# Four layers on 8 cores: hand-overs by tile or unit, reordered projections, zeroing on ScalarE, and a new order of turns

### What does this kernel compute?

```python
# layer 0: keep the better half of the channels of a sample, scale them
score = mean(x, axis=rows); key = r ** (1/score); sel = key >= median
x = x * (sel & (u < 0.9)) * (sum(score) / sum(score[sel]))
# layer 1: modulated norm, attention over the 64 rows, residual, norm again
h   = gamma * ln(x) + beta                     # gamma, beta from the condition
q, k, v = h @ Wqkv.T + bqkv
h1  = x + (softmax(q @ k.T) / 16 @ v) @ Wp.T + bp
x   = h1 + gamma * ln(h1) + beta
# layer 2: linear attention
q = softmax(ln(x) @ Wq + bq, axis=head_dim); k = softmax(ln(x) @ Wk + bk, axis=rows)
y = q @ (k.T @ v)                               # 16 x 16 context of each head
x = x + cond * (silu(ln(y) * (1 + scale) + shift) @ out_W + out_b)
# layer 3: graph attention to 20 neighbours, twice (d = 0, 1)
sf = [x, cond if row != 0] @ W_self.T + b_self
out = sf + sum_d softmax(mask_d(q_d @ k_d.T / 4) + label_d) @ (sf[:20] per head @ Wout_d) + bout_d
x = x + relu(out)
```

### What does the change do?

The zeroing of `vbd` and `vbd3` goes from GpSimd to ScalarE, as a new stream i there. GpSimd adds `bp` to x1 only after the first norm's output is done, and adds `bias1_row` to h1 ahead of the second norm's scale, not behind it. In layer 1 K is projected ahead of Q, `kbd` is built in two tiles, and the second energies come after the first transposes. In layer 2 the context is masked by tile, y is made and divided by tile in two banks, and silu's product is made by half. In layer 3 the projections Q of both directions come ahead of the values, ScalarE moves both Q ahead of the values, and the affinities are made by unit. All four orders of turns are new.

```diff
# ORDER: the strings of act, pool, pe and dve are all replaced
...
 # GpSimd, clear()
-                    pool.memset(vbd[g][:], 0.0).then_inc(s["vbd_zeroed", g], 1)
-                    pool.memset(vbd3[g][:], 0.0).then_inc(s["slots_cleared"], 1)
                     pool.memset(z3[g][:], 0.0).then_inc(s["zeros"], 1)
...
 # GpSimd, group(g)
-                pool.wait_ge(*done("l1_x", g))
+                pool.wait_ge(*done("n1_z", g))
                 pool.tensor_tensor(x1b[g][:], x1[g][:], bc(ROW("L1bp"), 1, TG), ALU.add).then_inc(s["l1_xb", g], 1)
-                yield
-                norm_scale("n1b")
                 yield
                 pool.wait_ge(*done("l1_h1", g))
                 pool.wait_ge(s["p_rows"], 32)
                 pool.tensor_tensor(h1b[g][:], h1[g][:], bias1_row[:, ts], ALU.add).then_inc(s["l1_hb", g], 1)
                 yield
+                norm_scale("n1b")
+                yield
                 norm_scale("n2")
                 yield
-                pool.wait_ge(*done("l1_x2", g))
+                pool.wait_ge(*done("n2_z", g))
...
 # ScalarE, new stream "i"
+            def clear():
+                for tile, cleared in ((vbd, "vbd_zeroed"), (vbd3, "slots_cleared")):
+                    for g in G:
+                        yield
+                        act.wait_ge(s["ones_set"], 2)
+                        whole = tile[g].rearrange(...)
+                        act.activation(whole, neg_half[:, 0:1].to_broadcast([P, 2176 if tile is vbd3 else 1088]), ACT.Copy, scale=0.0).then_inc(s[cleared, g], 1)
...
 # ScalarE, layer 3: q3t of d = 0 and 1 (was behind vbd3)
+                for d, bk_ in enumerate((D_, A_)):
+                    act.wait_ge(*done(f"l3_q{d}", g))
+                    ...
+                    yield
                 act.wait_ge(*done("l3_v", g))
-                act.wait_ge(s["slots_filled"], 2)
+                act.wait_ge(s["slots_filled", g], 1)
...
 # TensorE, layer 1
+                project_t(C_, "L1k", lambda k: ht[g][:, k], GR).then_inc(s["l1_k", g], 1)
+                yield
                 project_t(B_, "L1q", lambda k: ht[g][:, k], GR).then_inc(s["l1_q", g], 1)
-                yield
-                project_t(C_, "L1k", lambda k: ht[g][:, k], GR).then_inc(s["l1_k", g], 1)
...
-                    if u == 1:
+                    if u == 0:
                         yield
                         energies(1)
...
 # TensorE, layer 2: context in banks C and D, y of tile t in bank A or B
-                pe.wait_ge(*done("l2_ctxs1", g))
-                for t in range(TG):
+                for t in range(TG):
+                    yield
+                    if t == 0:
+                        pe.wait_ge(*done("l2_eq", g))
+                    pe.wait_ge(*done(f"l2_ctxs{t}", g))
...
+                    i.then_inc(s[f"l2_y{t}", g], 1)
...
 # TensorE, layer 3: k, q0, q1, affinities(0), values(), affinities(1), then the units
+                def affinities(u):
+                    t, d = u // 2, u % 2
+                    if t == 0:
+                        pe.wait_ge(*done("l3_kbd1", g))
+                        pe.wait_ge(*done(f"l3_qt{d}", g))
+                    if u > 0:
+                        pe.wait_ge(s["l3_z", g], u)
+                    for c in range(KC): ...            # 16 matmuls of one unit, was 32 of a tile
                     i.then_inc(s["l3_aff", g], 1)
...
+                affinities(0); yield; values(); yield; affinities(1)
                 for u in range(4):
                     yield
                     turn3(u)
-                    if u == 1:
+                    if u < 2:
                         yield
-                        affinities(1)
+                        affinities(u + 2)
                     yield
                     weigh3(u)
...
 # VectorE: kbd by tile, ctxs0/1 by tile, yr0/1 by tile, s0/1 by half
-                dve.tensor_tensor(yrow[g][:]..., heads(D_), bc(qrec[g][:], 2, D), ALU.mult).then_inc(s["l2_yr", g], 1)
+                for t in range(TG):
+                    yield
+                    dve.wait_ge(*done(f"l2_y{t}", g))
+                    dve.tensor_tensor(heads(yrow[g][:, t]), heads((A_, B_)[t][:, 0:C]), ..., ALU.mult).then_inc(s[f"l2_yr{t}", g], 1)
+                    dve.wait_ge(*done(f"l2_yr{t}", g))
+                    i = dve.bn_stats(stats[g][:, t, :], yrow[g][:, t])
...
-                    dve.wait_ge(s["l3_aff", g], t + 1)
+                    dve.wait_ge(s["l3_aff", g], u + 1)
```

More of the change, by code:

```diff
@@ L44 @@
 ORDER = {
[L45 to L48, removed]
+    "act": "ippaiia01i0100101000110a0011011a11000aa0001101011100110100001001101101111010a1a1",
+    "pool": "ia0i1i1a00a0a0011a001101i1011001000i11011011",
+    "pe": "pqppqqpapqqpqpqa0a1011a000110000100100a101011aa0111110a0000001001101101101010010a1010010a01001101a1110001011111100111",
+    "dve": "ppqapqpqpqpqa01010101j01000011a1000101010j111010j01aa10000a1000000110011101110110110j101001011100001111101011",
 }
@@ L54 @@
     "select_vectors": "p_key p_gt0 p_gt1 p_stat p_mask",
-    "l1_products": "l1_zt l1_q l1_k l1_v l1_ot l1_wp",
-    "l2_products": "l2_zt l2_k l2_q l2_v l2_ekt l2_eqt l2_ctx l2_y l2_yt l2_o",
-    "l3_products": "l3_xt l3_sfp l3_st l3_k l3_q0 l3_v l3_q1",
+    "l1_products": "l1_zt l1_k l1_q l1_v l1_ot l1_wp",
+    "l2_products": "l2_zt l2_k l2_q l2_v l2_ekt l2_eqt l2_ctx l2_y0 l2_y1 l2_yt l2_o",
+    "l3_products": "l3_xt l3_sfp l3_st l3_k l3_q0 l3_q1 l3_v",
     "l1_moved": "l1_h l1_qt l1_vbd l1_ots",
     "l2_moved": "l2_xn l2_kt l2_ke l2_qe l2_ek l2_eq l2_h l2_e0 l2_e1",
[L60 to L63, removed]
+    "l3_moved": "l3_xts l3_sft l3_qt0 l3_qt1 l3_vbd",
+    "l1_vectors": "l1_x l1_hv l1_kbd0 l1_kbd1 l1_h1 l1_a l1_x2",
+    "l2_vectors": "l2_kmax l2_qb l2_qmax l2_vs l2_ksum l2_krec l2_qsum l2_qrec l2_ctxs0 l2_ctxs1 l2_yr0 l2_yr1 l2_hv l2_s0 l2_s1 l2_og l2_x3",
+    "l3_vectors": "l3_nz l3_sf l3_kbd0 l3_kbd1",
     "pool_sums": "l1_xb l1_hb l2_xb l2_ksub l2_qsub l3_qn l3_qb l3_sfb",
@@ L219, in build @@
         names = """held ld_small ld_ident ld_const ld_mask ld_fw ld_w0 ld_w1 ld_w2 ld_row ld_side ld_cond ld_adj
-        zeros ones_set slots_cleared slots_filled side_own adj_own
+        zeros ones_set side_own adj_own
         p_cmax p_ln p_exp p_sil p_siderow p_turned p_qrow p_gaint p_gains p_kept p_rows p_bout p_outb p_q0b p_aw p_cn p_vb p_tm""".split()
-        unit_names += ["select_own", "pool_norm_own", "vbd_zeroed", "vbd_ready"]
+        unit_names += ["select_own", "pool_norm_own", "vbd_zeroed", "vbd_ready", "slots_cleared", "slots_filled"]
         s = {n: sem(n) for n in names}
@@ L286, in clear @@
                 for g in G:
-                    pool.memset(vbd[g][:], 0.0).then_inc(s["vbd_zeroed", g], 1)
-                    pool.memset(vbd3[g][:], 0.0).then_inc(s["slots_cleared"], 1)
                     pool.memset(z3[g][:], 0.0).then_inc(s["zeros"], 1)
-                pool.wait_ge(s["ld_small"], 16)
                 for g in G:
+                    yield
+                    pool.wait_ge(s["ld_small"], 16)
                     pool.wait_ge(s["vbd_zeroed", g], 1)
@@ L294, in clear @@
                                        ALU.mult).then_inc(s["vbd_ready", g], 1)
-                pool.wait_ge(s["slots_cleared"], 2)
                 for g in G:
+                    yield
+                    pool.wait_ge(s["slots_cleared", g], 1)
                     slots = vbd3[g][:].rearrange("p b d q h e -> p (b d q) h e")
-                    pool.tensor_copy(slots[:, :, :, D], bc(mask_q, 1, GB * 2 * HQ)).then_inc(s["slots_filled"], 1)
+                    pool.tensor_copy(slots[:, :, :, D], bc(mask_q, 1, GB * 2 * HQ)).then_inc(s["slots_filled", g], 1)
             def side_work():
@@ L384, in select @@
                 act.activation(esil[:], cond_pad, ACT.Exp, scale=-1.0).then_inc(s["p_exp"], 1)
+            def clear():
[3 more added lines that the diff above has]
+                        act.wait_ge(s["ones_set"], 2)
+                        whole = tile[g].rearrange("p b d q h e -> p (b d q h e)") if tile is vbd3 else tile[g].rearrange("p b q j e -> p (b q j e)")
+                        act.activation(whole, neg_half[:, 0:1].to_broadcast([P, 2176 if tile is vbd3 else 1088]), ACT.Copy, scale=0.0).then_inc(s[cleared, g], 1)
             def side_work():
@@ L483, in group @@
                 yield
+                for d, bk_ in enumerate((D_, A_)):
+                    act.wait_ge(*done(f"l3_q{d}", g))
+                    act.wait_ge(s["p_q0b"], 1)
+                    for k in range(KC):
+                        i = act.activation(q3t[g][:, d, k], halves(bk_)[:, k], ACT.Identity, bias=q0b[:, d, k:k + 1], scale=0.25)
+                    i.then_inc(s[f"l3_qt{d}", g], 1)
+                    yield
                 act.wait_ge(*done("l3_v", g))
-                act.wait_ge(s["slots_filled"], 2)
+                act.wait_ge(s["slots_filled", g], 1)
                 for h in range(HQ):
@@ L491, in group @@
```

(109 more changed lines are left out.)

### Where does the old version spend its time?

How to read it: one execution, slowest core, us unless ns; L and a number is a source line. 1 busy time by engine, 2 the same in 40 slices (tenths; PEclk the granted TensorE clock), 3 DMA queues, 4 the chain that set the end, 5 groups by cost and what they waited for, 6 DMA issues and landing times.

```text
span 149.4 us, 3155 instructions; the slowest of 8 cores (147.5 to 149.4 us)
## 1 busy us (share of the span) xinstructions
PE 109.0 (73%) x1268; PEld 86.6 (58%) x1268; DVE 102.2 (68%) x235; ACT 53.7 (36%) x123; POOL 47.4 (32%) x62
## 2 busy tenths in 40 slices
PE   0479931499997998732788995686998789958660
PEld 0478731368874777621566874454886578746540
DVE  0149896887989598756569897895554516079973
ACT  3400101305238576200224733901729140856530
POOL 8950032391000000052556243017002941032560
PEclk9999998557999999998579999999999999999998
DMA  3999999951970000000000000000000000001003
GB/s 98 200 316 297 300 289 246 384 193 40 238 148 0 0 4 2 4 0 0 0 0 0 0 0 0 7 0 2 0 4 0 0 4 0 4 4 35 4 0 105
DMA packets 4622, 10.94 MB, mean 73 GB/s; under 512 B 472, under 2 KB 3416, under 8 KB 4064
## 3 DMA queue, kind: packets, MB, share of 16 engines
q1 hardware_dynamic: 4048, 10.37, 24.8%
q10 hardware_dynamic: 560, 0.38, 1.2%
HBM read 10.20 MB, written 0.55 MB: 72 GB/s over the span
## 4 chain that ended last, share of the span: by engine, by line
PE 42%; DVE 23%; POOL 10%; issue 9%; ACT 8%; DMA 5%; ACTq 0%; DVEq 0%; POOLq 0%
PE bank L516 10%; PE bank L523 5%; DMA x<-in_x 5%; DVE stats L928 4%; POOL rstd L318 3%; DVE z L938 3%; PE bank L649 3%; PE bank L761 3%; PE bank L634 3%; PE bank L659 2%; PE bank L568 2%; PE bank L530 2%; POOL z L363 2%; PE bank L671 2%; PE bank L790 2%
## 5 line engine op out<-in xcount | busy, mean ns | idle before, releaser
L516 PE MATMUL bank<-ht,w 128*128 128x256 f32 x48 | 15.5, 487 | 2.8 <-ACT ht L403 1.7
L315 POOL TENSOR_SCALAR rstd<-mv 128x2 f32<-128x2 f32 x8 | 1.8, 221 | 43.0 <-DVE mv L932 43.0
L516 PEld LDWEIGHTS bank<-ht,w 128*128 128x128 f32 x48 | 11.6, 250 | 5.6 <-ACT ht L403 2.1
L523 PE MATMUL bank<-w,ht 128*128 128x256 f32 x48 | 12.2, 397 | 0.7 <-ACT ht L479 0.7
L516 PE MATMUL bank<-orow,w 128*128 128x80 f32 (+1 forms) x64 | 11.4, 332 | 0.0
L938 DVE TENSOR_SCALAR z<-x,mv,rstd 128x256 f32<-128x256 f32 x12 | 8.3, 732 | 4.5 <-POOL rstd L318 4.5
L523 PEld LDWEIGHTS bank<-w,ht 128*128 128x128 f32 x48 | 9.2, 199 | 2.5 <-ACT ht L479 0.9
L516 PEld LDWEIGHTS bank<-orow,w 128*128 128x128 f32 x64 | 9.4, 191 | 1.1 <-ACT orow L482 0.3
L1115 DVE TENSOR_TENSOR z<-bank,tmask 128x160 f32<-128x160 f32 x16 | 4.4, 316 | 7.0 <-PE bank L779 7.0
L363 POOL TENSOR_TENSOR z<-z,max 128x320 f32<-128x320 f32 x8 | 5.8, 728 | 8.2 <-DVE max L1119 8.2
L558 PE MATMUL bank<-small,x 128*128 128x2 f32 x16 | 3.7, 351 | 6.4 <-DMA x<-in_x 6.4
(11 more groups left out here) (157 smaller groups left out, 277.2 us busy)
## 6 DMA issues: line engine op xcount, KB each, us to landing
w<-in_w SPq DMA_DIRECT2D x2, 1024.0 KB, 16.8
w<-in_w SPq DMA_DIRECT2D x1, 1792.0 KB, 25.4
sample_rows<-kept SPq DMA_DIRECT2D x2, 768.0 KB, 8.9
first_w<-in_first_w SPq DMA_DIRECT2D x1, 1280.0 KB, 10.3
rowvec<-in_rowvec SPq DMA_DIRECT2D x1, 902.0 KB, 16.6
adj<-in_adj SPq DMA_DIRECT2D x1, 880.0 KB, 21.4
cond_row<-in_cond SPq DMA_DIRECT2D x2, 256.0 KB, 19.1
out<-q1t SPq DMA_DIRECT2D x4, 128.0 KB, 1.7
```

Of the source, the lines that this page charges most:

```text
L516: i = pe.matmul(dst[:, mh * n:(mh + 1) * n], W(name, k, mh * P, mh * P + P), rhs(k), start=(k == 0), stop=(k == KC - 1))
L523: i = pe.matmul(dst[:, t * C:(t + 1) * C], src[:, k, t * P:(t + 1) * P], W(name, k), start=(k == 0), stop=(k == KC - 1))
```

### How fast was the old version?

| measure | value |
|---|---|
| median of 3 runs | 150.09 us (149.91 to 150.38) |
| profiled execution, its own time | 151.16 us |
| span of its slowest core (core 3) | 149.4 us |
| spans of the 8 cores | 147.5 to 149.4 us |
| TensorE matmul busy | 109.0 us, 73% |
| VectorE busy | 102.2 us, 68% |
| ScalarE busy | 53.7 us, 36% |
| GpSimd busy | 47.4 us, 32% |
| chain that ended last, by engine | PE 42%, DVE 23%, POOL 10%, issue 9%, ACT 8%, DMA 5% |

### Did it help?

The edit saved 5.8% of the run time.

The changed kernel took 141.38 us (median of 4 runs, 140.58 to 141.9) against 150.00 us: ratio 0.9415, interval 0.9387 to 0.9443, 8.6 us less.

A forecast was written before the change was run, and what follows sets the result against it. Waits were taken to end on TensorE through layer 1, VectorE and GpSimd between layers, and all engines in the last group's layer 3. Sum: 3 + 2.5 + 0.7 - 1 = about 5 us, so 145 us, range 141 to 149.5.

The forecast's parts named there:

- Layer 3, both Q ahead of the values: Last group's layer 3: scores start earlier, but the values' spread still precedes the first weighted sum; 3 us reach the end.
- the 4.4 that was counted: Last group's layer 3: the first unit's scores can start about 4.4 us (1.98 + 2.47) earlier, ahead of the values.
- The bias sum of 1.26 us ahead of the norm's scale, twice: Between layers 1 and 2: each group's sum moves to where GpSimd was idle, 2 x 1.26, about 2.5 us gained.
- Context and y by tile: Layer 2: the second context mask of 0.68 us and half of y leave the path, about 0.7 us gained.
- The start: Group 1's norm, freed of GpSimd's sums: nothing gained as TensorE was busy with group 0; 1 us lost to idle.
- The new turns: Rival: engines wait behind the slower group, TensorE idles at start, lower clock longer; 4 us, near 151.5 us; slower 0.11.

### Why the direction was right and the gain larger than the sum

The prediction was 145 us, 141 to 149.5, and faster; measured were 141.38 us against 150.00. The direction held, the time lies near the low end, and the gain was 8.6 us where the sum said 5. That the time lies inside the range is in part luck: the largest piece that was measured, the new lists of layers 0 to 2, stands in no term of the sum.

The main cause: the new lists and the finer steps together let the two groups pass each other on engines that run their lists in order, ahead of the last group's layer 3. Of the 10.6 us between the two profiled executions, 10.3 are there when the last group's x3, the output of its layer 2, is made; 1.1 of them were there when layer 1 began. TensorE's wait for the norm between layers 1 and 2 fell from 5.1 to 1.0 us, since group 0 now runs ahead and group 1's attention fills the wait. VectorE takes group 0's `kmax`, the maximum over the keys, before group 1's norm, at 71.15 us and not at 78.93, where its input had been ready since 76.75. With the old lists for layers 0 to 2 put back alone, the kernel took 146.86 us against 150.82 of the kernel before: 4.8 us, over half of the gain, were gone. These old lists also bring GpSimd's sum back beside the second group's first norm (2.89 us, not 0.76), which cost 1.9 us when it was put back alone. How much of the 4.8 us is the passing of the groups by itself was not measured.

Step by step:

- *Layer 3, both Q ahead of the values: 3 us.* The path was wrong. The first masked scores of the last group came 3.3 us earlier after its x3 than before (15.5 against 18.8 us), somewhat less than the 4.4 that was counted. But the prediction saw the values' spread only ahead of the first weighted sum. It now stands on ScalarE ahead of the first exponential, which began at 123.44 us though its input was ready at 120.93. From x3 to that exponential it is 19.9 us, was 20.7: 2.5 of the 3.3 us were lost there, and from x3 to the end 0.3 us are left (35.2, was 35.5). With layer 3 put back, values first and affinities by tile, the kernel lost 2.6, 6.9 and 9.5 us in three sets of lists. Where it lost 2.6 us, the way from the last x3 to the end was 37.6 us; where it lost 6.9, that way was 35.5 us and the last x3 came later. How much is the order's own and how much the fit of the lists is left open.
- *The bias sum of 1.26 us ahead of the norm's scale, twice: 2.5 us.* The mechanism was right, the size was not. Put back alone the old order cost 4.2 us: 2.0 to 3.1 us on the way through layers 1 and 2 (slowest cores, core 0), the rest behind it, where the slowest core had a mean granted clock of 0.81 in a stretch in which another core had 1.00. Why its clock fell there is open. Between the two kernels the way from h1 to the sum x2 behind it shortened by 0.9 us in group 0 and 0.4 us in group 1, not by 1.26 each. And the changed lists put an adjacency sum of 1.95 us into the gap that was won in group 0, which the prediction did not see.
- *Context and y by tile: 0.7 us.* Too small. Waits that take the finer hand-overs of layers 1 and 2 back cost 3.6 us: about 1.0 us in group 0's own path, as the prediction looked at it, and 2.0 us where one group's step then waited for the other group's.
- *The start: nothing gained, 1 us lost.* This failed in sign. The second group's norm took 3.70 us beside GpSimd's sums, and 0.76 us with the sums behind it; with the sums put back beside it the kernel took 143.36 us against 150.14, a loss of 1.9 us. TensorE was busy with group 0 at that time, but that work was merely moved behind the other group's transposes, and K and Q of both groups were done 2.6 us earlier (37.5 against 40.1 us; 1.1 of it was there when layer 1 began). The Trainium skill's page "SBUF — State Buffer" (section "Who interferes with whom") says that a VectorE `tensor_scalar` in its two-port mode and a GpSimd operation exclude one another for a whole instruction. The trace agrees: the first of the norm's two tiles took 2.43 us beside a GpSimd sum of 2.35 us, and such a tile takes 0.41 us alone.
- *The new turns* were only priced as a risk, up to 151.5 us, a time that the prediction's own terms do not give (145 us and the 4 us of this risk make 149). With them the kernel won 4.8 us in layers 0 to 2, the norm beside GpSimd's sum included. The risk as it was told, TensorE idle for longer at the start and longer at its lower clock, did not come: from 26 to 32 us TensorE was busy for 5.67 us, before for 3.77, and from 32 to 36 us its granted clock was 0.95, before 0.56. ScalarE's zeroing was not put back alone; its last piece ended at 31.63 us, and ScalarE then waited 5.9 us for TensorE. New steps in lists that don't fit them are a risk all the same: the finer steps with the old lists throughout took 154.53 us against 150.14.

The single losses, 4.8, 4.2, 3.6, 2.6 and 1.9 us, add up to twice the gain. They are not shares: each piece taken back also spoils lists that were made for it.

### What carries over to other kernels?

Where engines run fixed lists for several streams of work, price the lists first: look for the engine's longest wait, and ask whether another stream's step could stand there. Finer hand-overs and lists belong together; a split step in an old list can put one stream's wait ahead of the other's work and cost more than it wins. An operation slowed by a neighbour (3.70 against 0.73 us for the same one in the other group) is a cost even where the engine behind it is busy, since that engine's order can be changed. And a step that is moved back on one engine's list stands ahead of whatever comes next there: the spread moved behind both Q held the exponential up by 2.5 us.

### What did the runs show of the hardware?

With the bias sum put back behind the norm's scale, cores that run the same program had different granted clocks late in the kernel: means of 0.81 and 1.00 over the same 12 us, with TensorE busy for 9.65 and 7.71 us there and spans of 143.7 and 140.2 us. On the slower of the two, the 16 matmuls of one weighted sum took 0.69 us at 130.88 us, those of a later one 1.17 us at 138.67; TensorE's waits in the stretch were 0.7 us or less. The metric takes the slowest core, so 2.0 us on that core's path came with 2.1 us more at its end.

Earlier in the kernel, behind TensorE's waits between the layers, both kernels show the lower of the clock's two levels (1.2 and 2.4 GHz): the first 8 projections of layer 2 took 3.78 us before and 3.60 us after, and the same number later 1.9 to 2.0 us. Over 70 to 76 us the granted clock was 0.50 before, where TensorE had waited 5.1 us, and 1.00 after.
